# Another order of products on TensorE, and of the queues of ScalarE and VectorE, in a transformer block with decayed attention

### What is the reference?

```python
q, k, v = proj(query, Wk, bk), proj(key, Wk, bk), proj(values, Wv, bv)
scores = einsum('bhqd,bhkd->bhqk', q, k) / sqrt(dk)
allow = tril(ones((S, S), bool), k=mask - 1)
scores_ = softmax(where(allow, scores, NEG)) * allow
distcum, disttotal = cumsum(scores_, axis=-1), sum(scores_, axis=-1, keepdims=True)
dist_scores = sqrt(clip((disttotal - distcum) * abs(i - j), 0, None))
total_effect = clip(exp(dist_scores * -softplus(gammas)), 1e-5, 1e5)
attn = softmax(where(allow, scores * total_effect, NEG))
concat = einsum('bhqk,bhkd->bhqd', attn, v) as (B, S, D)
x = layer_norm(query + concat @ Wo.T + bo, ln1_w, ln1_b)
ff = relu(x @ W1.T + b1) @ W2.T + b2
return layer_norm(x + ff, ln2_w, ln2_b)
```

### Which lines change?

On TensorE, each quarter now opens with its first scores and the turning follows; a weight product (`add_hidden`, or `project_rows` with `add_hidden`, or `turn_rows` with a score group) stands ahead of the second and third turning where only a score group stood, and a projection or a hidden product stands ahead of each value product. The first `values` of the whole kernel comes after two score groups. On ScalarE `effect` moves ahead of `features` in each quarter, the copies follow that, `reciprocals` and `concat_high` move, and the splits of the feed-forward weights (`split_high`) go to the end of a quarter. VectorE's queue is put in the order that answers to it, and the squared softplus is worked out before the loop. No instruction is added or taken away, and no wait but those of the first `values`. The core of the diff (the second and fourth quarter of ScalarE and the later quarters of VectorE go by the same pattern and are left out):

```diff
@@ -353,7 +353,7 @@
                 mm.then_inc(qk_mm, 1)
 
             def values(i, t):
-                if i == 0:
+                if i == 0 and t == 0:
                     pe.wait_ge(w_lo_ok, 1)
                 at = slice(P * t, P * t + P)
                 for k in range(KT):
@@ -469,27 +469,29 @@
 
             def step(i, now, last, ffn, done, ahead):
 
+                if now:
+                    scores(i, 0, 0)
                 if last:
                     transposes(i - 1, 2, 0)
-                if now:
-                    scores(i, 0, 0)
                 if ffn:
                     hidden(i - 2, 2)
                 if last:
                     transposes(i - 1, 2, 1)
                 if now:
                     scores(i, 0, 1)
+                if i == 0:
+                    pe.wait_ge(qk_ok, 1)
+                    values(0, 0)
+                if ffn:
+                    add_hidden(i - 2, 1)
                 if last:
                     transposes(i - 1, 2, 2)
-                if ffn:
-                    add_hidden(i - 2, 1)
                 if now:
                     scores(i, 0, 2)
-                if last:
-                    attend(i - 1, 2)
-                if now:
                     pe.wait_ge(v_ok, RT * i + 1)
                     queries_keys(i, 1)
+                if last:
+                    attend(i - 1, 2)
                 if ffn:
                     hidden(i - 2, 3)
                 if now:
@@ -499,81 +501,83 @@
                     add_hidden(i - 2, 2)
...
-                if now:
+
+
+                if now:
+                    scores(i, 2, 0)
                     transposes(i, 0, 0)
-                    scores(i, 2, 0)
                 if ffn:
                     hidden(i - 2, 6)
                 if now:
                     transposes(i, 0, 1)
                     scores(i, 2, 1)
-                    transposes(i, 0, 2)
                 if last:
                     pe.wait_ge(u_ok, RT * (i - 1) + 1)
                     project_rows(i - 1, 1)
                 if ffn:
                     add_hidden(i - 2, 5)
                 if now:
+                    transposes(i, 0, 2)
                     scores(i, 2, 2)
                     if last:
                         pe.wait_ge(u_ok, RT * i)
                     else:
                         pe.wait_ge(qk_ok, NQ * i + 3)
                     queries_keys(i, 3)
+                if ffn:
+                    hidden(i - 2, 7)
+                if now:
                     attend(i, 0)
-                if ffn:
-                    hidden(i - 2, 7)
+                if last:
+                    turn_rows(i - 1, 0)
+
+
+                if now:
+                    scores(i, 3, 0)
+                    transposes(i, 1, 0)
+                if ffn:
                     add_hidden(i - 2, 6)
-                if last:
-                    turn_rows(i - 1, 0)
-
-
-                if now:
-                    transposes(i, 1, 0)
-                    scores(i, 3, 0)
+                if now:
+                    scores(i, 3, 1)
+                if last:
+                    turn_rows(i - 1, 1)
+                if now:
                     transposes(i, 1, 1)
-                    scores(i, 3, 1)
-                if last:
-                    turn_rows(i - 1, 1)
+                    scores(i, 3, 2)
+                if ffn:
+                    add_hidden(i - 2, 7)
                 if now:
                     transposes(i, 1, 2)
-                if ffn:
-                    add_hidden(i - 2, 7)
-                if now:
-                    scores(i, 3, 2)
+                if last:
+                    hidden(i - 1, 0)
+                if now:
                     attend(i, 1)
-                if last:
-                    hidden(i - 1, 0)
                 if ahead:
                     pe.wait_ge(qk_ok, NQ * i + 4)
                     queries_keys(i + 1, 0)
@@ -587,8 +591,6 @@
 
             pe.wait_ge(wk_lo_ok, 1)
             queries_keys(0, 0)
-            pe.wait_ge(qk_ok, 1)
-            values(0, 0)
             pe.wait_ge(const_ok, CONSTS)
             over_batches(step)
 
@@ -729,23 +731,20 @@
 
                 if last:
                     turned(i - 1, 2, 0)
+                    effect(i - 1, 3)
                 if ffn:
                     features(i - 2, 2)
                 if last:
                     turned(i - 1, 2, 1)
-                    effect(i - 1, 3)
                     turned(i - 1, 2, 2)
-                for f in split_in(NQ * i):
-                    split_high(f)
+                if now:
+                    first_exp(i, 0)
+                if i == 0:
+                    value_rows(0, 0)
+                if now:
+                    qk_copy(i, 1)
                 if last:
                     reciprocals(i - 1, 2)
-                if now:
-                    first_exp(i, 0)
-                if last:
-                    concat_high(i - 1, 2)
-                if now:
-                    qk_copy(i, 1)
-                if last:
                     second_exp(i - 1, 3, 0)
                 if ffn:
                     features(i - 2, 3)
@@ -755,76 +754,76 @@
                     deviation2(i - 3)
                 if now:
                     value_rows(i, 1)
+                if last:
+                    concat_high(i - 1, 2)
+                for f in split_in(NQ * i):
+                    split_high(f)
 
...
 
             weight_high(0, wk_hi, wk_raw)
+            act.wait_ge(gam_dve, 1)
+            nc.scalar.activation(g_tmp[:, 1], g_tmp[:, 0], ACT.Exp).then_inc(gam_act, 1)
             weight_high(1, wv_hi, wv_raw)
             act.wait_ge(col_in, 16 * COLS)
             qk_copy(0, 0)
-            act.wait_ge(gam_dve, 1)
-            nc.scalar.activation(g_tmp[:, 1], g_tmp[:, 0], ACT.Exp).then_inc(gam_act, 1)
             weight_high(2, wo_hi, wo_raw)
             act.wait_ge(const_ok, CONSTS)
-            value_rows(0, 0)
             over_batches(step)
 
...
 
             weight_low(0, wk_lo, wk_hi, wk_raw).then_inc(wk_lo_ok, 1)
             inputs_low(0)
-            weight_low(1, wv_lo, wv_hi, wv_raw).then_inc(w_lo_ok, 1)
             dve.wait_ge(col_in, 16 * COLS)
             chain = [0]
 
@@ -871,22 +872,20 @@
 
             minus_abs, y, two_y, inv, z, zz, acc, sp = (g_tmp[:, n] for n in range(8))
             then(nc.vector.scalar_tensor_tensor(minus_abs, g_in[:], -1.0, g_in[:], ALU.mult, ALU.min))
-            weight_low(2, wo_lo, wo_hi, wo_raw).then_inc(w_lo_ok, 1)
+            dve.wait_ge(gam_act, 1)
+            then(nc.vector.tensor_scalar(two_y, y, 2.0, None, ALU.add))
+            then(nc.vector.reciprocal(inv, two_y))
+            then(nc.vector.tensor_tensor(z, y, inv, ALU.mult))
+            then(nc.vector.tensor_tensor(zz, z, z, ALU.mult))
+            then(nc.vector.tensor_scalar(acc, zz, 1.0 / 15, None, ALU.mult))
+            for n in range(13, 1, -2):
+                then(nc.vector.scalar_tensor_tensor(acc, acc, 1.0 / n, zz, ALU.add, ALU.mult))
+            then(nc.vector.scalar_tensor_tensor(acc, acc, 1.0, z, ALU.add, ALU.mult))
+            then(nc.vector.tensor_scalar(acc, acc, 2.0, None, ALU.mult))
+            then(nc.vector.scalar_tensor_tensor(sp, g_in[:], 0.0, acc, ALU.max, ALU.add))
+            then(nc.vector.tensor_tensor(gamma2[:], sp, sp, ALU.mult))
+            weight_low(1, wv_lo, wv_hi, wv_raw).then_inc(w_lo_ok, 1)
             dve.wait_ge(const_ok, CONSTS)
-
-            def squared_softplus():
-                dve.wait_ge(gam_act, 1)
-                then(nc.vector.tensor_scalar(two_y, y, 2.0, None, ALU.add))
-                then(nc.vector.reciprocal(inv, two_y))
-                then(nc.vector.tensor_tensor(z, y, inv, ALU.mult))
-                then(nc.vector.tensor_tensor(zz, z, z, ALU.mult))
-                then(nc.vector.tensor_scalar(acc, zz, 1.0 / 15, None, ALU.mult))
-                for n in range(13, 1, -2):
-                    then(nc.vector.scalar_tensor_tensor(acc, acc, 1.0 / n, zz, ALU.add, ALU.mult))
-                then(nc.vector.scalar_tensor_tensor(acc, acc, 1.0, z, ALU.add, ALU.mult))
-                then(nc.vector.tensor_scalar(acc, acc, 2.0, None, ALU.mult))
-                then(nc.vector.scalar_tensor_tensor(sp, g_in[:], 0.0, acc, ALU.max, ALU.add))
-                then(nc.vector.tensor_tensor(gamma2[:], sp, sp, ALU.mult))
 
...
                 if now:
                     mask_scores(i, 0, 0)
                     mask_scores(i, 0, 1)
+                if last:
+                    decayed_scores(i - 1, 3)
+                if now:
+                    mask_scores(i, 0, 2)
+                if ffn:
+                    hidden_low(i - 2, 2)
                 if done:
                     moments2(i - 3)
-                if ffn:
-                    hidden_low(i - 2, 2)
-                if now:
-                    mask_scores(i, 0, 2)
-                if last:
-                    decayed_scores(i - 1, 3)
+                if now:
```

(112 more changed lines are left out.)

22 lines of the change are left out of this document (4 added, 18 removed).

### Where does the old version spend its time?

One profiled execution on the slowest core, in us unless ns is written; L12 is line 12 of the kernel. 1 busy time (PEld: TensorE's weight loads), 2 busy tenths in 40 slices (PEclk: granted clock), 3 DMA queues, 4 the chain that ended last, 5 costly groups with the idle time before them and its releaser, 6 DMA issues.

```text
span 1648.9 us, 34612 instructions
## 1 busy us (share of the span) xinstructions
PE 1490.7 (90%) x13056; PEld 1233.0 (75%) x13056; DVE 1121.3 (68%) x3843; ACT 1036.6 (63%) x2677; POOL 135.1 (8%) x96
## 2 busy tenths in 40 slices
PE   5577999999999999999999999999999999999797
PEld 4455877777787777778778777877778777777686
DVE  5889467585766768577576857757676675867432
ACT  3885666666656667566576756756666666666522
POOL 5001001020010101000010100101010000100100
PEclk8797999999999999999999999999999999999999
DMA  8854555555555555555555555556555545554576
GB/s 289 273 212 161 196 184 195 192 195 192 203 192 191 207 183 209 190 185 193 193 216 181 203 188 210 183 180 218 187 205 193 202 182 192 210 187 180 212 286 255
DMA packets 62774, 334.12 MB, mean 203 GB/s; under 512 B 8209, under 2 KB 8209, under 8 KB 29457
## 3 DMA queue, kind: packets, MB, share of 16 engines
q1 hardware_dynamic: 62608, 331.92, 56.5%
HBM read 306.72 MB, written 25.17 MB: 201 GB/s over the span
## 4 chain that ended last, share of the span: by engine, by line
PE 58%; DVE 19%; ACT 15%; issue 5%; DMA 1%; SPq 1%; DVEq 0%; ACTq 0%
PE bank L199 17%; PE bank L201 16%; PE bank L200 16%; ACT w_sb L626 4%; PE bank L385 4%; DVE w_sb L936 4%; DVE w_sb L926 3%; PE bank L399 3%; DVE w_sb L914 3%; ACT pt_sb L656 2%; ACT h_hi L716 2%; ACT h_sb L706 1%; ACT w_sb L635 1%; ACT w_sb L633 1%; DVE w_sb L932 1%
## 5 line engine op out<-in xcount | busy, mean ns | idle before, releaser
L902 DVE CUSTOM_DVE_ANT_0 s_sb<-bank,mask 128x256 f32<-128x256 f32 (+7 forms) x512 | 130.1, 305 | 295.2 <-PE bank L385 292.8
L199 PE MATMUL bank<-xt_hi,w_ring 128*128 128x256 f32 x1024 | 297.1, 290 | 1.9 <-ACT h_sb L706 1.9
L200 PE MATMUL bank<-xt_lo,w_ring 128*128 128x256 f32 x1024 | 289.6, 283 | 0.0
L201 PE MATMUL bank<-xt_hi,w_ring 128*128 128x256 f32 x1024 | 288.9, 282 | 0.0
L706 ACT ACTIVATE h_sb<-bank,b_col 128x256 f32<-128x256 f32 x256 | 107.2, 469 | 257.7 <-PE bank L201 225.1
L199 PE MATMUL bank<-w_ring,h_hi 128*128 128x512 f32 x512 | 207.8, 406 | 3.9 <-DVE h_lo L1001 3.9
L646 ACT ACTIVATE p_sb<-w_sb,nm 128x32 f32<-128x32 f32 (+7 forms) x512 | 205.4, 404 | 0.0
L200 PE MATMUL bank<-w_ring,h_hi 128*128 128x512 f32 x512 | 203.9, 398 | 0.0
L201 PE MATMUL bank<-w_ring,h_lo 128*128 128x512 f32 x512 | 203.4, 397 | 0.0
L199 PEld LDWEIGHTS bank<-xt_hi,w_ring 128*128 128x128 f32 x1024 | 193.4, 189 | 10.7 <-issue 6.3
L626 ACT ACTIVATE w_sb<-s_sb,nm 128x161 f32<-128x161 f32 (+7 forms) x512 | 163.9, 404 | 48.7 <-DVE nm L910 46.6
(11 more groups left out here) (120 smaller groups left out, 3079.6 us busy)
## 6 DMA issues: line engine op xcount, KB each, us to landing
w_ring<-w_split SPq DMA_DIRECT2D x256, 1024.0 KB, 4.8
w_split<-w_ring SPq DMA_DIRECT2D x32, 512.0 KB, 5.4
x_raw<-x_t SPq DMA_DIRECT2D x16, 512.0 KB, 4.0
c_raw<-ctx_t SPq DMA_DIRECT2D x16, 512.0 KB, 5.0
u_sb<-x_rows SPq DMA_DIRECT2D x16, 512.0 KB, 5.8
ring_raw<-w SPq DMA_DIRECT2D x32, 256.0 KB, 5.5
out<-rows SPq DMA_DIRECT2D x16, 512.0 KB, 7.0
wk_raw<-wk SPq DMA_DIRECT2D x1, 1024.0 KB, 4.8
```

Source lines behind the costliest of these rows:

```text
L199: nc.tensor.matmul(dst, a_hi, b_hi, start=start, stop=False)
L200: nc.tensor.matmul(dst, a_hi, b_lo, start=False, stop=False)
L201: return nc.tensor.matmul(dst, a_lo, b_hi, start=False, stop=stop)
L902: m = nc.vector.tensor_tensor_reduce(out=s_sb[:, c % 2, W_AT[b] + 1:W_AT[b] + 1 + WIDTH[b]], in0=s_bank[n % 2][:, at:at + WIDTH[b]], in1=m ...
```

### What were the times without the change?

| what | value |
|---|---|
| median of 3 runs | 1649.91 us (1649.91 to 1651.48) |
| the profiled execution's own time | 1650.72 us |
| its span | 1648.9 us |
| TensorE busy | 1490.7 us, 90% |
| VectorE busy | 1121.3 us, 68% |
| ScalarE busy | 1036.6 us, 63% |
| GpSimd busy | 135.1 us, 8% |
| mean granted TensorE clock | 0.979 |

### Did it help?

Run time went down by 4.0%.

| | before | after |
|---|---|---|
| median, us | 1650.70 (4 runs, 1649.91 to 1652.61) | 1583.90 (4 runs, 1583.22 to 1587.90) |
| profiled execution: its own time, span, us | 1650.72, 1648.9 | 1583.35, 1581.6 |
| TensorE / VectorE / ScalarE busy, us | 1490.7 / 1121.3 / 1036.6 | 1489.3 / 1129.6 / 1038.3 |
| TensorE busy share | 90% | 94% |
| mean granted clock | 0.979 | 0.976 |

The ratio is 0.9599, with a 95% interval of 0.958 to 0.9617: 66.8 us faster. The work is the same (1490.7 and 1489.3 us busy on TensorE); what went is idle time of TensorE. Here the share of matmuls rises from 90 to 94% and that of weight loads from 75 to 78%.

A forecast was written before the change was run, and what follows sets the result against it. TensorE was taken to bound the steady state. Waits gone (-75 us), earlier starts (-8) and new waits (+12) gave -71 us, start and end -4 more: 1650 - 75 = 1575 us, between 1555 and 1615 us.

The forecast's parts named there:

- Steady state, -71 us forecast: TensorE between 150 and 1500 us: 75 us of waits gone, 8 us from earlier starts, 12 us of new waits.
- 75 of 82.1 us of waits: TensorE's short steady waits, 62.3 us of them for ScalarE's copy of a turned quad; 75 us taken as gone.
- 8 us more for products that start under the tail of the one before: On TensorE, about 80 removed stops let the next product start early, about 0.1 us each, -8 us.
- 12 us of new small waits: Small new stops expected in the steady state under the new order, +12 us.
- The copy lands about 1 us before the turning wants it: ScalarE's copy, behind three effect passes of about 1.17 us each, still ends about 1 us before TensorE's next turning.
- The start, -4 us forecast: Start and end, bound by ScalarE and VectorE chains, may give 4 us: first running sum no longer behind splits and softplus.
- The way to a slower kernel: Effect waiting on running sums delays features and copies; 0.4 us net per quad, 64 quads: about 1675 us; slower, chance 0.05.

### Why was the prediction right, and where it missed?

Forecast: 1575 us, between 1555 and 1615 us. Measured: 1583.9 us, 4.0% faster than before.

**The main cause.** TensorE bounds the steady state, and it was idle for 5.6 us of each 97.3 us period in short stops, most of them ahead of a turning or a value product that needed ScalarE's copy of the one turning bank. TensorE's new order puts other products ahead of each such place, and the queues of ScalarE and VectorE are moved to suit it. The stops are gone: from 150 to 1500 us the turnings' wait fell from 47.4 to 0.6 us and the value product's from 14.9 to 1.3 us, and the period from 97.28 to 92.20 us. The 14 periods from the second batch to the last became 71.4 us shorter, and the start and the end together 4.1 us longer, so that the profiled span is 67.3 us shorter.

**Steady state, -71 us forecast, -71.4 us measured.** The forecast took 75 of 82.1 us of waits as gone, 8 us more for products that start under the tail of the one before, and 12 us of new small waits. Measured per period between batches 2 and 13: TensorE's idle time fell from 5.64 to 0.88 us, and its busy time from 91.65 to 91.32 us (so about 5 us in 14 periods, not 8). Within the idle time there is a new wait of 0.44 us for the hidden layer's low part (about 6 us, not 12). The wait of the rows' turning, which was counted among those that go, only fell from 0.75 to 0.44 us a batch. The terms missed by up to 6 us each and cancelled; that the sum came out within 1 us is partly luck.

**The copy lands about 1 us before the turning wants it.** Right: in the quarter that was read, ScalarE's copy of the turning bank ended 0.87 us before the third turning began. The Trainium skill, "Perfetto Trace Analysis", section Matmuls, advises rotating independent groups through different banks so that an engine's emptying of one overlaps the next group's products. This kernel has one bank for its turnings and reaches the same overlap by order: other products stand where the next turning would wait.

**The start, -4 us forecast, +5.0 us measured.** This is the step that failed: the start and the end were to give 4 us more, since the first running sum no longer stands behind the splits and the softplus. The end gave 0.8 us and the start cost 5. The changed kernel copies the first V product out behind ScalarE's first exponential, and the second projection needs that bank: it waited 4.17 us and began at 32.69 us. With the start alone put back it began at 27.17 us, and the kernel took 1577.9 us, 6.0 us less. That fits the copy's delay in size and place; the softplus and the weights' low parts went back in the same run, so their share was not measured apart. Two other parts of the change looked guilty in the trace, as the turnings wait up to 4.5 us for copies in the first 150 us, and were not: putting the effect back in the first two steps cost 7.1 us (1591.0), and putting the splits back 5.8 us (1589.7).

**What the prediction left out.** It treated TensorE's order as the whole cause and the other queues as a risk. The new order alone gave 1664.4 us, 13.7 us slower than before, though it removed every wait for a turned quad. In the old ScalarE queue a copy that waits for quad 0's value product stood ahead of a relu that TensorE needed next; TensorE stopped about 2.7 us a batch and then ran for a few us at a lower clock (0.50 and then 0.70 over 8 us in the batch that was read), 5.5 us a batch in all. Moving that one copy later as well gave 1677.6 us, as the stop came back through VectorE. The new queues alone gave 1712.4 us. With TensorE's order and only quad 0's value chain moved later in both queues (four calls) the kernel took 1601.7 us, 49.0 us less than before. It has the start of the kernel before; with the same start the changed kernel took 1577.9 us, so these four calls and TensorE's order give 67% of that 72.8 us gain. The other 23.8 us come from the rest of the queue moves and were not divided further. With the effect's early place taken out of the changed kernel it took 1651.6 us, as VectorE's queue has the work that needs the effect early and stood 3.6 us a quarter at it.

**The way to a slower kernel** that was named, the effect waiting at the head of ScalarE's queue for VectorE's running sums, did not come about: no wait of ScalarE's effect is among its waits from 150 to 1500 us.

### What carries over to other kernels?

When a saturated engine has many short stops at one shared buffer, put a run of independent work between its uses; the sum of those waits over the steady stretch (82.1 us) was here a good measure of what came back (71.4 us). Then go through the other in-order queues for every instruction that waits for work which has just moved later, and move it behind whatever the saturated engine needs first; a producer and its consumers on two queues have to move together. Judge the start of the kernel as a case of its own: here its 20 us of waits for turned quads cost nothing that showed, and one late copy that frees a shared bank fits what was lost.

### What did the runs show of the hardware?

A stop of TensorE cost 1.6 to 2.0 times its length, on average over eleven periods, when it came to about 3 us, since a lower clock followed it. Short stops had no such price: in the kernel before the granted clock was 1.00 on average over 700 to 1400 us, where the turnings stopped 29 times for up to 0.9 us. With one stop of 2.7 us a batch (TensorE's order alone) its busy time was 94.1 us a period, 2.8 us above the changed kernel's 91.3. With one stop of 3.3 to 3.8 us a batch (one ScalarE copy moved as well) it was 94.3 us. With one of 3.2 us (the new queues with TensorE's old order) it was 93.5 us, 1.9 us above the kernel before. The price was not the same behind each stop: after one of 2.78 us the granted clock was 0.50 and then 0.70 over the next 8 us, and after others of 2.7 us it was 0.58 to 0.67 for 4 us and then 0.90 to 1.00. After one of 3.29 us it was 0.50 for 4.15 us. A granted clock of 0.50 is the lower of TensorE's two levels, 1.2 GHz. The Trainium skill, "TensorE: Matmul & The Clock Gate", section What's actually happening, says that a clock gate is set by how busy the array has been of late; the trace agrees, as in the steady stretch the granted clock fell behind the long stops and not behind the short ones.

The gain of queues that are right for each other is not the sum of the parts: +13.7 us for TensorE's new order alone, +61.7 us for the new queues of ScalarE and VectorE alone, -66.8 us together.
